# Running sums of log decays: spread to all partitions through DRAM instead of through TensorE

## What was changed

The sums are now also made as 16 rows of 128 by one product (`lnout` as the weights, the triangle as the data), beside the products that make `ncla`. VectorE copies them to `cla_rows`. The sync queue stores these 8 KB to DRAM, waits for the store, and reads 8 of the rows back onto all 128 partitions (512 KB) into a tile `cla`, from which ScalarE takes both exponentials. The eight 128x128 products of the step's end (sixteen records, two passes each) go. The first two projections of a step wait for the banks' last readers among the projections of the step before, and no longer for `cdecay`. The store of the empty rows is cut into four parts, issued behind the reads of steps 0 and 1; the loads of the gate and up weights (`load_gu`) stand behind the step's read in the same queue.

```diff
+    cla_kept = nc.dram_tensor("cla_kept", [2, NC, 4, P], F32).ap()
+        cla = sa("cla", [P, NU, P])
+        cla_rows = sa("cla_rows", [NC * 4, P])
 ... (sync queue)
+                def spread_cla(s):
+                    sp.wait_ge(cla_rows_ready, s + 1)
+                    if s > 0:
+                        sp.wait_ge(cdecay_done, s)
+                    sp.dma_start(cla_kept[s % 2].rearrange("c f t -> (c f) t"), cla_rows[:, :])\
+                        .then_inc(cla_stored, 16)
+                    sp.wait_ge(cla_stored, 16 * (s + 1))
+                    sp.dma_start(cla[:, :, :].rearrange("p (c h) t -> p c h t", h=H),
+                                 cla_kept[s % 2, :, 0:H, :].partition_broadcast(P)).then_inc(cla_loaded, 16)
+                def store_pads(n):
+                    part = slice(n * E // 4, (n + 1) * E // 4)
+                    sp.dma_start(routed[0:TRASH, :].rearrange("(e r) f -> r e f", r=REGION)[0:P, part],
+                                 pad_rows[:, :].unsqueeze(1).broadcast_to([P, E // 4, ROW])).then_inc(pads_stored, 16)
                 sp.wait_ge(pads_ready, 2)
-                sp.dma_start(routed[0:TRASH, :].rearrange("(e r) f -> r e f", r=REGION)[0:P],
-                             pad_rows[:, :].unsqueeze(1).broadcast_to([P, E, ROW])).then_inc(pads_stored, 16)
                 for s in range(NB):
...
                     if 2 < s + 2 < NB:
                         load_x(s + 2)
+                    spread_cla(s)
+                    if s < 2:
+                        store_pads(2 * s)
+                        store_pads(2 * s + 1)
                     if 1 <= s <= GU_PARTS:
                         load_gu(s - 1)
 ... (gpsimd, before the scatter; VectorE likewise, before it writes `rows`)
-                        wait_apart(pool, (pads_stored, 16), (slots_ready, s - 1), (rows_copied, s - 1))
+                        wait_apart(pool, (pads_stored, 64), (slots_ready, s - 1), (rows_copied, s - 1))
 ... (ScalarE)
-                        act.wait_ge(claB_done, s + 1)
+                        act.wait_ge(cla_loaded, 16 * s + 16)
                         act.wait_ge(ncla_ready, s + 1)
                         if a:
                             act.wait_ge(attn_ready, NC * s)
                         for u in range(NU):
-                            ins = act.activation(decay[:, u, :], bank[2 + u // 4][:, unit(u)], ACT.Exp, bias=ncla[:, u:u + 1])
+                            ins = act.activation(decay[:, u, :], cla[:, u, :], ACT.Exp, bias=ncla[:, u:u + 1])
                         ins.then_inc(decay_done, 1)
                         if a:
                             act.wait_ge(x1_done, NC * s)
-                        for q in range(2):
-                            ins = act.activation(cdecay[:, 4 * q:4 * q + 4, :].rearrange("p a b -> p (a b)"),
-                                                 bank[2 + q][:, :], ACT.Exp)
-                        ins.then_inc(cdecay_done, 1)
+                        act.activation(cdecay[:, :, :], cla[:, :, :], ACT.Exp).then_inc(cdecay_done, 1)
 ... (TensorE)
-                    if g == 0:
-                        wait(pe, cdecay_done, s)
+                    if g < 2:
+                        wait(pe, qk_evac, 4 * s + g - 1)
...
-                                  lnout[:, :, 0:H], start=True, stop=True).then_inc(clas_done, 1)
+                                  lnout[:, :, 0:H], start=True, stop=True)
+                        pe.matmul(bank[4][0:NC * 4, P:2 * P], lnout[:, :, :].rearrange("p a b -> p (a b)"), tri_incl[:, :],
+                                  start=True, stop=True).then_inc(clas_done, 1)
...
-                    if f:
-
-                        pe.wait_ge(qk_evac, 4 * s + 4)
-                        for u in range(NU):
-                            ins = pe.matmul(bank[2 + u // 4][:, unit(u)],
-                                            lnout[:, u // H, u % H:u % H + 1].broadcast_to([P, P]), tri_incl[:, :],
-                                            start=True, stop=True)
-                        ins.then_inc(claB_done, 1)
 ... (VectorE)
                         dve.tensor_scalar(ncla[:, :], bank[4][:, 0:NU], -1.0, None, ALU.mult).then_inc(ncla_ready, 1)
                         dve.wait_ge(ncla_ready, s + 1)
+                        dve.tensor_copy(cla_rows[:, :], bank[4][0:NC * 4, P:2 * P]).then_inc(cla_rows_ready, 1)
                         dve.tensor_tensor(end_diff[:, :], bank[4][:, NU:2 * NU], ncla[:, :], ALU.add)\
                             .then_inc(diff_ready, 1)
```

More of the change, by code:

```diff
@@ L270, in build @@
         cdecay_done = sem("cdecay_done")
-        claB_done = sem("claB_done")
+        cla_rows_ready = sem("cla_rows_ready")
+        cla_stored = sem("cla_stored")
+        cla_loaded = sem("cla_loaded")
         clas_done = sem("clas_done")
@@ L1281, in step @@
                         h2c.wait()
-                        wait_apart(dve, (pads_stored, 16), (scattered[1 - par], 16),
+                        wait_apart(dve, (pads_stored, 64), (scattered[1 - par], 16),
                                    (scattered[par], 16 + 16 * NC * TOP_K * (j - 1)))
```

## The program it belongs to

```python
h = _layernorm(x) * (1 + ca) + sa
# in chunks: qc, kc, vc, bc, ap are [batch, chunk, head, 128, ...]
cla = jnp.cumsum(jnp.log(ch(ap) + 1e-06), axis=3)          # sums of the log decays within a chunk
decay = jnp.exp(cla - jnp.swapaxes(cla, -1, -2))           # 128 x 128 for each chunk and head
decay = jnp.where(causal, decay, 0.0)
attn = jnp.einsum('bnhcd,bnhed->bnhce', qc, kc) * jnp.swapaxes(bc, -1, -2) * decay
y_local = jnp.einsum('bnhce,bnhed->bnhcd', attn, vc)
chunk_decay = jnp.exp(cla)
decay_to_end = jnp.exp(cla_end - cla)
delta = jnp.einsum('bnhcd,bnhce->bnhde', vc, kc * bc * decay_to_end)
# scan over chunks: y = q @ state * chunk_decay + y_local; state = state * total_decay + delta
x = x + ga * y
x = x + gb * experts(_layernorm(x) * (1 + cb) + sb)        # top 4 of 32 experts a token
```

## Where the time went without the edit

| | |
|---|---|
| time, median of 3 runs | 696.38 us (692.48 to 698.13) |
| the profiled execution, its own time | 693.05 us |
| its span | 691.3 us |
| steps (attention and routing) end, experts begin | about 366 us |
| busy: TensorE, VectorE, ScalarE, GpSimd | 71%, 55%, 43%, 48% |
| granted TensorE clock, mean of the span | 0.875 |
| data moved | 102.17 MB, mean 148 GB/s |

### One profiled run, no edit

How to read it: one execution, slowest core, us unless ns; L and a number is a source line. 1 busy time by engine, 2 the same in 40 slices (tenths; PEclk the granted TensorE clock), 3 DMA queues, 4 the chain that set the end, 5 groups by cost and what they waited for, 6 DMA issues and landing times.

```text
span 691.3 us, 12962 instructions
## 1 busy us (share of the span) xinstructions
PE 490.8 (71%) x2720; PEld 379.5 (55%) x2721; DVE 381.8 (55%) x1398; ACT 294.2 (43%) x951; POOL 330.8 (48%) x331
## 2 busy tenths in 40 slices
PE   5799985739486594631216888898988989888860
PEld 3476662536364463531115676777776767666740
DVE  3647884538464484816542344444565556555673
ACT  1356754427362465421301444444444444444440
POOL 2022074642727347463672554554565555555650
PEclk9999997959988698665556999999999999999995
DMA  6791151420605103550223644446585866657445
GB/s 211 186 264 53 73 187 67 139 103 5 212 24 174 48 31 107 135 171 31 92 104 102 200 149 135 151 147 226 178 297 167 268 207 221 219 164 232 116 135 182
DMA packets 60837, 102.17 MB, mean 148 GB/s; under 512 B 10747, under 2 KB 44552, under 8 KB 60352
## 3 DMA queue, kind: packets, MB, share of 16 engines
q1 hardware_dynamic: 37952, 46.97, 24.6%
q0 software_dynamic: 13888, 33.85, 13.5%
q10 hardware_dynamic: 8960, 20.97, 9.1%
HBM read 59.47 MB, written 46.47 MB: 153 GB/s over the span
## 4 chain that ended last, share of the span: by engine, by line
PE 45%; DVE 17%; issue 12%; another core or an unknown queue 11%; DMA 5%; POOL 4%; ACT 3%; DVEq 1%; ACTq 1%; SPq 0%; POOLq 0%
PE bank L594 15%; PE bank L607 9%; PE bank L585 5%; POOL routed_rows L764 3%; PE bank L603 3%; PE bank L970 2%; PE bank L950 2%; DVE stats L1342 1%; DVE shared L1141 1%; PE bank L930 1%; DVE shared L1195 1%; PE bank L1003 1%; ACT shared L845 1%; DMA shared<-routed_rows 1%
## 5 line engine op out<-in xcount | busy, mean ns | idle before, releaser
L444 POOL DMA_INDIRECT weighted_rows<-shared x160 | 163.8, 1023 | 144.9 <-ACT shared L530 93.7
L764 POOL DMA_INDIRECT routed_rows<-rows_mem,slot_u x128 | 130.2, 1017 | 52.6 <-issue 39.2
L594 PE MATMUL bank<-gu_sb,shared 128*128 x640 | 139.4, 342 | 15.5 <-DVE shared L461 11.2
L594 PEld LDWEIGHTS bank<-gu_sb,shared 128*128 128x128 f32 x640 | 103.5, 196 | 26.2 <-issue 24.8
L461 DVE COPY shared<-bank 128x256 f32<-128x256 f32 x160 | 67.4, 421 | 70.6 <-PE bank L585 48.6
L607 PE MATMUL bank<-shared 96*128 x320 | 102.5, 403 | 2.0 <-ACT shared L524 1.0
L520 ACT ACTIVATE shared<-bank 128x96 f32<-128x96 f32 x160 | 39.9, 249 | 141.4 <-PE bank L594 111.2
L530 ACT ACTIVATE shared<-bank,shared 128x256 f32<-128x256 f32 x160 | 75.4, 472 | 44.7 <-PE bank L607 26.2
L469 DVE TENSOR_TENSOR shared<-bank,shared 128x96 f32<-128x96 f32 x160 | 41.0, 256 | 81.4 <-ACT shared L520 42.6
L585 PE MATMUL bank<-ident,shared 128*128 128x128 f32 x320 | 63.8, 281 | 14.7 <-DMA shared<-routed_rows 14.0
L970 PE MATMUL bank<-shared 128*128 128x512 f32 x128 | 66.5, 649 | 0.0
(11 more groups left out here) (176 smaller groups left out, 784.9 us busy)
## 6 DMA issues: line engine op xcount, KB each, us to landing
shared<-routed_rows SPq DMA_DIRECT2D x160, 129.0 KB
rows_mem<-weighted_rows ACTq DMA_DIRECT2D x32, 512.0 KB
routed_rows<-rows_mem SPq DMA_DIRECT2D x1, 4128.0 KB, 24.5
x_all<-in_x SPq DMA_DIRECT2D x8, 512.0 KB
out<-rows_mem ACTq DMA_DIRECT2D x16, 256.0 KB
gu_sb<-in_gu SPq DMA_DIRECT2D x4, 960.0 KB
shared<-in_dw SPq DMA_DIRECT2D x2, 1536.0 KB
weighted_rows<-shared POOLq DMA_INDIRECT x160
```

The source lines that it names most:

```text
L444: pool.indirect_dma_start(out=weighted, out_offset=bass.IndirectOffsetOnAxis(ap=dest[:, k:k + 1].bitcast(U32), axis=0), in_=ye[:, k, :], i ...
L594: ins = pe.matmul(bank[2 + p1][:, 0:2 * I], xeT[:, p1, kt, :], gu_sb[:, bass.ds(known[q - 1 + FETCH], 1), kt * 2 * I:(kt + 1) * 2 * I] .re ...
L764: pool.indirect_dma_start(out=routed, out_offset=bass.IndirectOffsetOnAxis(ap=slot_u[:, par, u:u + 1], axis=0), in_=rows[:, par, c, k, :], ...
```

## A guess before measuring

No engine bounds the ten steps (first 366 us): work passes between engines, with pauses between. Under 6 us gained (0.7 us times 8), against 1.6 us for the copy, gave about 4 us: 692 us, range 679 to 706.

## Measured

Change in run time: +1.3%.

| | before | after |
|---|---|---|
| time, median | 694.35 us (10 runs, 689.89 to 701.23) | 704.28 us (10 runs, 697.41 to 710.96) |
| ratio after to before | | 1.0126, 95% interval 1.0083 to 1.0170 |
| span of the profiled execution | 691.3 us | 702.9 us |
| granted clock, mean of the span | 0.875 | 0.866 |
| first read of an expert's block issued at | 367.25 us | 378.52 us |

The kernel became slower. Nearly all of the loss lies ahead of the experts: their reads begin 11.27 us later, and the span is 11.6 us longer. In the tables of runs a ratio compares only the undisturbed runs of both kernels and a median is over all of them, so the two differ by some tenths of a per cent.

The account below looks back on a forecast made before the run.

Parts of the forecast that it names:

- the length of the v products: First projection of each step: only an earlier start, at most 0.73 us, was forecast; no change in length was priced.
- a gain was given to them: v products could start up to 0.73 us sooner once ScalarE's modulation ends; 0.7 us times 8, under 6 us.
- the added transfers were put at nothing: Store and read, asked for mid-step and wanted at its end, expected hidden; pads' 24.5 us should end before step 2 needs them.
- the eight products of a step's end: TensorE at each step's end: 2.05 us goes in each of eight steps, 16 us in all, little of it on the path.
- The store and the read are hidden: Sums' trip through DRAM: asked for in the middle of a step, wanted at the end, so expected to cost nothing.
- the small copy: VectorE's added copy ahead of end_diff: about 0.2 us a step, 1.6 us in all, against the gain.
- The way to the other side that was named: Full queues lengthen mid-step pauses beside the later weight load: 2 us in each of six steps, 709 us; slower by over 1%: 0.24.

## Afterwards

### Why the prediction was wrong

The forecast was 692 us, a gain of about 4 us; the kernel took 704.28 us against 694.35, a ratio of 1.0126. Three of its steps failed: the length of the v products (the first projection of each step) was carried over, a gain was given to them that another wait takes, and the added transfers were put at nothing.

**The main cause: the work that was taken away had kept TensorE's clock up.** The forecast took the eight products of a step's end as 2.05 us that could go, and carried the v products behind them over at their old 3.7 us. The products filled the time in which TensorE otherwise waits for ScalarE's modulation or VectorE's mask. Without them TensorE idles 1.54 to 2.23 us there, and in three of eight steps the granted clock fell from 1.00 to 0.50 (2.4 to 1.2 GHz): the v products took 6.50, 5.44 and 5.44 us instead of 3.69, 3.75 and 3.75, 6.2 us in all (in step 7 the clock stood at 0.50 from 252.5 to 255.5 us), and the chain that ended last goes through each of them. It is the missing array work that lowers the clock: two wide unread products in the same place kept the v products at 3.75 us, while eight tiny ones, as many instructions with 0.54 us of array time, left them at 6.49 and 5.44. What it costs was shown on one chip: putting the eight products back unread took the changed kernel from 704.07 to 698.57 us (ratio to before from 1.0030 to 0.9959). The Trainium skill, in "TensorE: Matmul & The Clock Gate", section "What's actually happening", says that the throttled state is the default and that activity releases the throttle. The trace of step 1 agrees: 0.50 from 38.4 to 41.5 us behind a stretch with 0.93 us of work in 2.40.

**The gain went to the exponentials; the v products got almost none of it.** The forecast said that without the products the v products could start up to 0.73 us sooner in each step, as soon as ScalarE's modulation ends, and gave as much to ScalarE's exponentials. It left out VectorE's mask, which TensorE needs for counting places just ahead of the v products. Step 7 before, and then after:

```profile
245.81 1.05 DVE L1429 TENSOR_REDUCE mask<-picks 128x128 bf16<-128x512 f32 x1
246.92 0.24 PE L1076 MATMUL bank<-mask,tri_strict 128*128 128x160 bf16 x1
```

```profile
250.23 1.03 DVE L1443 TENSOR_REDUCE mask<-picks 128x128 bf16<-128x512 f32 x1
251.31 0.24 PE L1089 MATMUL bank<-mask,tri_strict 128*128 128x160 bf16 x1 [2.22 <-DVE mask L1443]
```

The mask was ready at 246.86 us, only 0.06 us before TensorE came to it: with the products gone TensorE waits for the mask instead. From the mask's end to the v products it took 0.29 us before and 0.29 after, and in steps 3 to 6 the gain was 0.11, 0.37, 0.01 and 0.23 us. The exponentials did begin sooner, by 0.45 to 1.40 us in steps 1 to 7, counted from the transposes of the next input ahead of them. With the transfers, unread products in place and the exponentials reading the tile, one chip gave 0.9959 of before; with the same transfers and the exponentials reading the products, 1.0049. That is a gain of 0.9% by the ratios, though only 2.2 us by the medians (700.79 to 698.57).

**"The store and the read are hidden" was right for the wait and wrong for the cost.** ScalarE never stood idle for the tile: the trace lists no such wait ahead of the exponentials. Yet with all transfers added and the old products kept and used, the kernel took 1.0049 of before on one chip (1.0009 to 1.0089) and 1.0150 on another (1.0098 to 1.0203). The row product and the copy alone took 0.9996, so the cost sits in the transfers or in their order, not in the small copy, which took 0.28 us a step where the forecast charged 0.2.

**The way to the other side that was named, 709 us by longer pauses beside the later weight load (12 us on 696.38 would make 708), is not borne out in its trigger, and open as to the pauses.** With that load put back ahead of the step's store and read the median stayed at 706.22 us (696.48 before, same chip), over six runs from 691.18 to 711.11. The wait of VectorE ahead of ncla did grow from 12.7 to 25.1 us, but its other pauses shrank about as much: all of VectorE's sum to 62.5 us before and 63.5 after, from 60 to 366 us. ScalarE's grew from 51.4 to 76.6 us there; whether that lies on the path no run shows, and longer pauses may be how the transfers cost what they cost.

**What stays open.** On the one chip that timed all four kernels the ratios add up as 0.5% for the transfers, 0.9% back for the exponentials that read the tile (with the banks freed), and 0.7% for taking the products away: 0.3% in all. Elsewhere the sizes differ: the change cost 1.0126 where it was first timed, and the transfers 1.0150 on a third. There the pair of wide and tiny products, which differs in the clock, gave medians of 687.31 and 687.43 us, too scattered to tell; a share of the instructions' number is not excluded by time. In the two traces the changed kernel is 6.1 us behind at the end of the v products of step 7 (256.99 against 250.90 us) and 11.27 us at the first read of an expert's block; the last 5.2 us fall behind the last slow v products, and what takes them was not isolated. Which transfer costs the 0.5 to 1.5% (the read of 512 KB, the pads in steps 0 and 1) was not tried apart.

### What to carry to other kernels

Work of TensorE that looks like pure cost may fill a wait ahead of larger products; before it is taken away, look at what TensorE will do in its place and at the granted clock behind stretches in which it idles. List every wait that stands ahead of the next work, since the second-latest sets what the removal can gain. Price the matmuls that follow at both clock levels, and read the windows around them first when a kernel with less work is slower. Hiding a transfer behind a step shows that nobody waits for its data, not that it is free.

### What was not expected of the hardware

- The clock falls on short gaps inside a busy kernel: 1.54 us of waiting behind 1.07 us of transposes (with 2.85 us of waiting ahead of them) was enough to run the next 6.50 us mostly at 1.2 GHz; the same gap of 1.54 us in step 2, behind a wait of only 0.31 us, left the v products at 3.77 us. In steps 5, 6 and 7 TensorE waited 2.23, 2.23 and 2.22 us behind the same transposes, and the v products took 5.44, 3.75 and 5.44 us. So the same code is hit in some steps and not in others, and the length of the gap alone does not tell which.
- The eight exponentials of 128x128 took a median of 454 ns each from a tile in SBUF and 379 ns from PSUM; they overlap, and the eight together took 2.50 instead of 2.17 us, which hands back 0.33 us a step.
- From step 3 on there are pauses that the profile lays to no engine and no transfer of the program: 8.38 us of VectorE at 276.67 and 12.13 us of ScalarE at 279.53 in one step of the changed kernel, while VectorE had none over 2 us from 55 to 100 us:

```profile
276.67 0.61 DVE L1227 SCALAR_TENSOR_TENSOR state<-state,decays,bank 128x128 f32<-128x128 f32 x2 [8.38 <-remote]
279.53 0.28 ACT L867 ACTIVATE shared<-bank 128x128 f32<-128x128 f32 x1 [12.13 <-remote]
```

The Trainium skill, in "Runtime: NRT & Kernel Launch", section "Instruction fetch mechanics", says that a taken branch whose target is out of the window makes the sequencer wait for a fetch. The trace does not bear this out as the cause here: step 2, the first in the loop, has no such pause, and VectorE still pauses 7.89 and 5.44 us in step 8, behind the loop. What stands beside the pauses is the scatter of the rows: in the kernel before it begins at 91.44 us, and in each of VectorE's nine pauses over 4 us its queue moved 0.40 to 1.35 MB, while a transfer of instructions shows in one of the nine. No run here isolates the cause.
